# A decoder layer on eight cores: transfers reordered in the ramp, and the second normalisation split three and one with ScalarE applying it

## The diff under test

Three things. The loads: the last group of input weights and the second block of output weights are issued behind the first trip of the running sums and the store of the head decays, not ahead of them, and in the turns the later broadcasts and the reload of x are issued behind the placing of the decays. The ramp: the low and high splits of groups 3 and 4 move behind the work of the first turns on ScalarE and VectorE, ScalarE starts the convolution of block 4 one turn ahead (before its `Silu` of the gate), and GpSimd does the second decay of turn 0 ahead of a difference. The second normalisation: it takes tiles 0 to 2 together and then tile 3, VectorE computes the factor and an offset, and ScalarE applies them with one activation a tile; `weight_rows(1)` moves behind the first quantised product's operands, and `first_low(2)` and `first_low(3)` each move one wait later.

```diff
             sp.wait_ge(ld_x[1], 16)
-            for g, (c0, n) in enumerate(GROUPS):
+            def channels_in(g):
+                c0, n = GROUPS[g]
                 sp.dma_start(raw_win[g], winT[:, c0:c0 + n].rearrange("(k p) n -> p k n", p=P)).then_inc(ld_win[g], 16)
+
+            for g in range(4):
+                channels_in(g)
...
             wout_in(0)
-            wout_in(1)
             sp.wait_ge(c32d, 1)
             cums_out(0)
             cums_in(0)
             cums_out(1)
             sp.wait_ge(hed, 1)
             sp.dma_start(spread, heads_e).then_inc(sp_w, 16)
+            channels_in(4)
+            wout_in(1)
             cums_in(1)
...
-                if i == 0:
-                    sp.wait_ge(subd, 2)
-                    cums_in(2)
-                if i == 1:
-                    sp.wait_ge(subd, 4)
-                    cums_in(3)
-                if i == 3:
-                    sp.wait_ge(subd, 6)
-                    sp.dma_start(xc, x).then_inc(ld_res, 16)
                 if 1 <= n < NX - 1:
                     wout_in(n + 1)
...
                         sp.dma_start(placed_m[u % 3][r, :, r].rearrange("p x t h -> p x (t h)"), v[r]
                                      ).then_inc(placed[u % 3], 16)
+                if i == 0:
+                    sp.wait_ge(subd, 2)
+                    cums_in(2)
+                if i == 1:
+                    sp.wait_ge(subd, 4)
+                    cums_in(3)
+                if i == 3:
+                    sp.wait_ge(subd, 6)
+                    sp.dma_start(xc, x).then_inc(ld_res, 16)
...
@@ GpSimd, in the turns
                     decay(n, 1)
+                if n == 0:
+                    decay(n, 2)
                 if c < NX:
                     pool.wait_ge(cin, c + 3)
                     difference(c)
-                if 0 <= n < NX:
+                if 1 <= n < NX:
                     decay(n, 2)
@@ ScalarE
             conv_out(2)
-            win_split(3)
             conv_out(3)
...
                 if i == -1:
+                    wout_scaled(n)
+                    win_split(3)
                     win_split(4)
+                    conv_in(c + 3)
                 elif c < NX:
-                    conv_in(c + 2)
+                    if i:
+                        conv_in(c + 2)
                     conv_out(c + 2)
...
-            root(slice(0, TH), 3)
+            root(slice(0, 3), 3)
+
+            def normalized(tt):
+                nc.scalar.activation(zn[:, tt, :], xc[:, tt, :], ACT.Identity, bias=nb[:, tt:tt + 1],
+                                     scale=rn[:, tt:tt + 1]).then_inc(zr, 1)
+
+            act.wait_ge(nbr, 1)
+            for tt in range(3):
+                normalized(tt)
+            root(slice(3, TT), 4)
             weight_high(5)
-            root(slice(TH, TT), 4)
+            act.wait_ge(nbr, 2)
+            normalized(3)
@@ VectorE, second normalisation
             weight_rows(0)
-            first_low(2)
             dve.wait_ge(ssq, 1)
             root_of(ps[:, 7, 0:TT], slice(0, TT), 1.0 / DIN)
-            first_low(3)
+            first_low(2)
             refined(rs, slice(0, TT), 2)
...
+            def offsets(t):
+
+                nc.vector.scalar_tensor_tensor(out=nb[:, t], in0=mv[:, t, 0], scalar=-1.0, in1=rn[:, t],
+                                               op0=ALU.mult, op1=ALU.mult).then_inc(nbr, 1)
 
             residual(0)
-            link(residual(1))
+            residual(1)
+            link(residual(2))
             spread_of(0)
-            link(spread_of(1))
-            root_of_pair(0)
-            third = own.mark(residual(2))
-            refined(rn, slice(0, TH), 3)
-            normalized(0)
-            normalized(1)
-            fourth = own.mark(residual(3))
-            own.wait(third)
-            spread_of(2)
-            own.wait(fourth)
+            spread_of(1)
+            link(spread_of(2))
+            root_over(range(3))
+            first_low(3)
+            refined(rn, slice(0, 3), 3)
+            own.wait(own.n)
+            offsets(slice(0, 3))
+            link(residual(3))
             link(spread_of(3))
-            root_of_pair(2)
-            largest_z(0)
-            largest_z(1)
-            refined(rn, slice(TH, TT), 4)
-            normalized(2)
-            normalized(3)
-            weight_rows(1)
-            largest_z(2)
-            largest_z(3)
+            root_over(range(3, TT))
+            refined(rn, slice(3, TT), 4)
+            own.wait(own.n)
+            offsets(slice(3, TT))
+            for tt in range(TT):
+                largest_z(tt)
...
+                    weight_rows(1)
                     dve.wait_ge(wsb, 1)
                     gated_linear(0)
```

More of the change, by code:

```diff
@@ L122, in decoder_layer @@
         rn = sb("rn", [P, TT])
+        nb = sb("nb", [P, TT])
         xn = sb("xn", [P, 2 * KD * L], BF16)
@@ L333, in decoder_layer @@
         zr = sem("zr")
+        nbr = sem("nbr")
         t2 = sem("t2")
@@ L721, in gate_silu, with wout_scaled @@
                 nc.scalar.activation(gs[:, q % 3], ps[:, 1, :], ACT.Silu).then_inc(gsd, 1)
+            def wout_scaled(n):
+                act.wait_ge(ld_wout[n % 2], 16 * (n // 2 + 1))
+                nc.scalar.activation(wout_h[:, n, :], wst[:, n % 2], ACT.Identity,
+                                     scale=nw[:, n:n + 1]).then_inc(wout_high, 1)
             for i in TURN:
@@ L1069, in spread_of, with root_over @@
                 return nc.vector.bn_stats(st6[:, tt, :], xc[:, tt, :])
-            def root_of_pair(tt):
-                for t in (tt, tt + 1):
+            def root_over(tiles):
+                for t in tiles:
                     ins = nc.vector.bn_aggr(mv[:, t, :], st6[:, t, :])
                 link(ins)
[L1075 to L1079, removed]
+                t = slice(tiles[0], tiles[-1] + 1)
+                root_of(mv[:, t, 1], t)
+            def offsets(t):
+                nc.vector.scalar_tensor_tensor(out=nb[:, t], in0=mv[:, t, 0], scalar=-1.0, in1=rn[:, t],
+                                               op0=ALU.mult, op1=ALU.mult).then_inc(nbr, 1)
             residual(0)
-            link(residual(1))
+            residual(1)
+            link(residual(2))
             spread_of(0)
-            link(spread_of(1))
-            root_of_pair(0)
-            third = own.mark(residual(2))
-            refined(rn, slice(0, TH), 3)
-            normalized(0)
-            normalized(1)
-            fourth = own.mark(residual(3))
-            own.wait(third)
-            spread_of(2)
-            own.wait(fourth)
-            link(spread_of(3))
-            root_of_pair(2)
-            largest_z(0)
-            largest_z(1)
-            refined(rn, slice(TH, TT), 4)
-            normalized(2)
-            normalized(3)
-            weight_rows(1)
-            largest_z(2)
-            largest_z(3)
+            spread_of(1)
[6 more added lines that the diff above has]
+            link(residual(3))
+            link(spread_of(3))
+            root_over(range(3, TT))
[4 more added lines that the diff above has]
+                largest_z(tt)
             for lin in range(2):
```

## What the kernel has to compute

```python
h = layernorm(x)                                   # x: 4 x 512 tokens x 512
proj = h @ in_proj_w.T                             # gate, xBC, dt
xBC = silu(causal_conv4(xBC)); dt = softplus(dt + dt_bias)
y = ssd(x * dt, dt * A, B, C) + D * x              # state-space mixer, 64 heads of 16
hg = y * silu(gate)
x = x + (rmsnorm(hg) * norm_w) @ out_proj_w.T
z = layernorm(x)                                   # the second normalisation
a = smooth_quant_linear(z, guw)                    # smoothing needs the largest |z| of each column
x = x + smooth_quant_linear(silu(a_gate) * a_up, dnw)
z = layernorm(x)
for e in range(8):                                 # 8 experts, top-p weights
    x += w[:, e] * (silu(z @ gate_w[e].T) * (z @ up_w[e].T)) @ down_w[e].T
```

## Where the time went without the edit

| | |
|---|---|
| time, median of 3 runs | 488.96 us (488.04 to 514.68) |
| profiled execution, its own time | 489.11 us |
| its span, slowest core (core 7) | 487.6 us |
| spans of the cores | 481.4 to 487.6 us |
| 0 to 25 us: PE / DVE / ACT busy | 9.25 / 12.64 / 9.21 us |
| 25 to 62 us: PE / DVE / ACT / POOL busy, granted clock | 34.77 / 30.30 / 26.29 / 19.41 us, 0.91 |
| 62 to 130 us: PE / DVE busy, granted clock | 65.11 / 60.22 us, 1.00 |
| 162 to 182 us: PE / DVE / ACT busy, granted clock | 11.24 / 16.52 / 5.53 us, 0.81 |
| 182 to 231 us: PE / DVE busy, granted clock | 31.79 / 38.69 us, 0.67 |
| 231 to 487 us: PE busy, granted clock | 253.10 us, 1.00 |

### Its profile

The page is one execution under the profiler, slowest core; times in us unless marked ns, Lnnn a source line. Parts: engine busy times, 40 slices in busy tenths (PEclk is TensorE's granted clock), DMA queues, the critical chain, the costliest instruction groups (busy, mean ns, idle before and its releaser), DMA issues.

```text
span 487.6 us, 9465 instructions; the slowest of 8 cores (481.4 to 487.6 us)
## 1 busy us (share of the span) xinstructions
PE 436.1 (89%) x3298; PEld 303.6 (62%) x3298; DVE 339.2 (70%) x512; ACT 242.6 (50%) x325; POOL 89.1 (18%) x100
## 2 busy tenths in 40 slices
PE   0798999999999935757999999999999999999997
PEld 0565665566664524333885885867858778587683
DVE  3677989989877879786386686573875838838131
ACT  1569556565543425652475554463553636636020
POOL 5456444545421003012600000000000000000000
PEclk9998899999999966757999999999999999999999
DMA  5976757453477922010698478475584765843001
GB/s 122 295 206 156 128 146 170 104 173 94 103 150 231 307 96 87 1 44 1 194 284 252 136 202 278 138 218 201 177 271 135 231 226 139 272 115 125 2 1 43
DMA packets 59775, 76.23 MB, mean 156 GB/s; under 512 B 6544, under 2 KB 43920, under 8 KB 59344
## 3 DMA queue, kind: packets, MB, share of 16 engines
q1 hardware_dynamic: 58576, 75.51, 53.8%
q10 hardware_dynamic: 1152, 0.12, 0.2%
HBM read 70.50 MB, written 0.92 MB: 146 GB/s over the span
## 4 chain that ended last, share of the span: by engine, by line
PE 63%; DVE 12%; issue 7%; ACT 6%; DMA 6%; SPq 2%; POOL 2%; DVEq 1%; POOLq 0%; ACTq 0%
PE ps L1310 18%; PE ps L1312 18%; PE ps L1311 18%; PE ps L1466 3%; DMA spread_c<-in_upT 2%; SPq L484 2%; DMA room<-decays 1%; DMA spread_c<-cums 1%; PE ps L1553 1%; DMA cums<-worka 1%; DVE win L944 1%; DVE wsc L1140 1%; PE ps L1453 1%; PE ps L1450 1%; PE ps L1535 1%
## 5 line engine op out<-in xcount | busy, mean ns | idle before, releaser
L1310 PE MATMUL ps<-bT,win 128*128 128x256 bf16 x256 | 70.1, 274 | 0.1
L1312 PE MATMUL ps<-bT,win 128*128 128x256 bf16 x256 | 70.1, 274 | 0.0
L1311 PE MATMUL ps<-cT,win 128*128 128x256 bf16 x256 | 70.1, 274 | 0.0
L1310 PE MATMUL ps<-bT,worka 128*128 128x256 bf16 x256 | 69.8, 273 | 0.0
L1311 PE MATMUL ps<-cT,worka 128*128 128x256 bf16 x256 | 69.8, 273 | 0.0
L1312 PE MATMUL ps<-bT,workb 128*128 128x256 bf16 x256 | 69.8, 273 | 0.0
L1290 DVE TENSOR_TENSOR gs<-cacc,ps 128x512 f32<-128x512 f32 x32 | 21.8, 681 | 56.6 <-ACT cacc L825 56.4
L825 ACT ACTIVATE cacc<-ps 128x512 f32<-128x512 f32 x32 | 18.8, 588 | 64.0 <-PE ps L1312 64.0
L817 ACT ACTIVATE xn<-gs 128x512 bf16<-128x512 f32 x32 | 20.1, 629 | 59.0 <-DVE gs L1290 56.7
L1293 DVE TENSOR_TENSOR spread_c<-gs,xn 128x512 bf16<-128x512 f32 x32 | 22.7, 708 | 27.0 <-ACT xn L817 27.0
L1273 DVE TENSOR_TENSOR workb<-room,worka 128x1024 bf16<-128x1024 f32 x32 | 37.4, 1221 | 2.8 <-ACT worka L647 2.8
(11 more groups left out here) (274 smaller groups left out, 974.3 us busy)
## 6 DMA issues: line engine op xcount, KB each, us to landing
room<-in_downT SPq DMA_DIRECT2D x32, 512.0 KB, 5.1
room<-in_gateT SPq DMA_DIRECT2D x30, 512.0 KB, 4.7
room<-in_upT SPq DMA_DIRECT2D x30, 512.0 KB, 5.3
room<-in_winT SPq DMA_DIRECT2D x4, 1024.0 KB, 14.6
spread_c<-cums SPq DMA_DIRECT2D x16, 256.0 KB, 5.4
room<-decays SPq DMA_DIRECT2D x64, 64.0 KB, 2.7
et<-spread SPq DMA_DIRECT2D x8, 448.0 KB
wst<-in_woutT SPq DMA_DIRECT2D x8, 256.0 KB, 7.3
```

Source lines behind the costliest of these rows:

```text
L1310: nc.tensor.matmul(dst, wh, mh, start=first, stop=False)
L1311: nc.tensor.matmul(dst, wh, ml, start=False, stop=False)
L1312: return nc.tensor.matmul(dst, wl, mh, start=False, stop=last)
```

## Forecast, written ahead of the run

The prediction took VectorE and waits, not TensorE, to set the pace in the ramp and second normalisation. From 488.6 us it took 1 us for the ramp and 2 us for the normalisation: 485.6 us, range 482.8 to 488.6.

## Measured

Change in run time: +0.56%.

The changed kernel takes 492.11 us, median of 6 runs (489.4 to 492.63), against 488.89 us before; the ratio is 1.0056, 95% interval 1.0039 to 1.0072. It is slower by about half a per cent: within 2%, but on the other side of the forecast and outside its range. Some runs of either kernel come out some per cent longer whatever the change (514.68 us above is one), and the ratios leave them out where the medians do not.

A forecast was written before the change was run, and what follows sets the result against it.

The forecast's parts named there:

- the ramp: 25 to 62 us: earlier sums and GpSimd operands against a lost VectorE filler; net 1 us saved, between 2 saved and 1 lost.
- the normalisation: Second normalisation, 162 to 182 us: 3.2 us off VectorE's path, about 1.2 us comes back, net 2 us saved.
- keep their work: Mixer's turns and experts, where TensorE is busy nearly all the time: work unchanged, no term in the sum.
- The slower side: Turn 0's decays and second sums land late behind 1.25 MB; turn 1's mask slips 3 to 4 us; about 490.5 us.
- the first link: Start of the ramp: first running sums, without gate weights ahead of them, come some 3 us earlier.
- the lost filler: Ramp: group 3's 2.28 us split no longer runs while TensorE projects block 4; VectorE may idle and split later.

## Afterwards

### Why the prediction was wrong

It forecast 485.6 us, 1 us from the ramp and 2 us from the normalisation, counted down from 488.6 us (the measured median before was 488.96). The kernel takes 492.11 us against 488.89, ratio 1.0056 (1.0039 to 1.0072).

**The main cause was left out of the sum.** The prediction said that the mixer's turns "keep their work" and gave no price to the new order of transfers inside them. The work is the same, but each of two 1 MB broadcasts of running sums now goes out right ahead of the 448 KB of decays for the next head group. Those decays reached VectorE 13.15 us after their issue on the slowest core; VectorE waited 3.83 us, TensorE 4.17 us, and the products after that wait ran at half clock (1.90 us for 1.03). One turn took 20.1 us on that core where the kernel before takes 13.5, and 16.5 to 19.3 us on four others (14.5 to 15.5 before). With only this order put back the changed kernel took 489.11 us (ratio to before 0.9997); with only this order put into the kernel before, that one took 492.64 us (1.0068). With the broadcasts still behind the placing, but behind the next decays too, it was 489.54 us (1.0007). That settles the place: the order of the small, awaited transfer and the large one that nobody awaits yet. In the mean of the cores the decays of head group 2 landed 11.0 us after their issue with the broadcast right ahead of them, 8.7 us with it right behind, and 7.0 us in the kernel before, where they were 5.0 to 9.0 us early. The Trainium skill, page "DMA: Bandwidth & Descriptors", section "Queues, rings and completion order", says that on each DMA engine the descriptors of one issuer are consumed in ring order; the late landing behind the 1 MB (11.0 us in the mean, 8.7 with the two swapped) agrees with it.

**The slower side named the wrong transfers.** The strongest way to a slower kernel was to be the decays of group 0 and the second sums, late behind the two moved loads in the ramp. A longer wait of VectorE for the decays of group 0 did appear (0.53 to 3.10 us by core, 0 to 1.16 before), yet the ramp as a whole ended at the same time: head group 2 started at 61.3 us in the mean against 61.2. Decays queued behind bulk was the right mechanism, but it cost its time in the turns, with the decays of groups 2 and 3, and not in the ramp.

**The ramp: the first link right, the gain nil.** The sums were to come 3 us earlier, and GpSimd's first difference did start 3.0 us earlier (36.05 against 39.06 us, slowest cores). Of this, 1 us was to reach the end. None did: head group 2 started at 61.3 us in the mean, 61.2 before. By the rows, VectorE's wait for group 0's decays and the splits, now one piece of 5.86 us right ahead of the mask of group 1, used it up; that mask starts at 60.3 us in the mean, 58.7 before. The forecast had named the lost filler and priced it too low. How the loss divides between the wait and the splits is not shown, as no run puts the splits back alone. With the loads and the order inside the turns both put back, the first difference started at 38.3 us in the mean again, and the time was the same within the measurement (ratio 1.0002, against 0.9997 with the loads left behind).

**The normalisation: the right mechanism, a term of 2 us that measured 0.8.** VectorE did lose the two pairs of applications and the reduction. The way from the sum of squares to the column maxima became 1.4 us shorter, and 0.6 to 0.7 us came back in the first quantised product: the reduction with the two small operations behind it takes 1.77 us where the wait was 1.28. The forecast gave back 1.2 us of 3.2; 2.4 us came back. The rows name most of it: a low split of 1.23 us now stands inside the chain, where the next pair's residual used to fill the wait for the root, and the way to the first residual is only 0.7 us shorter for it; the last tile's root is a wait of 0.77 us; the first quantised product takes 0.7 us more; and the rest, some 0.4 us, is of the size of the two offsets and the waits ahead of them. This division is a reading of rows, and no run tested its terms one by one. Alone on the kernel before, the new normalisation took 489.07 us, ratio 1.0002 (0.9982 to 1.0021): nothing that can be measured.

### What to carry to other kernels

When transfers of one issuer change places, list for each small transfer that somebody waits for what stands ahead of it in the queue, and when its reader comes; a large one that isn't due for two turns belongs behind it. Do this for the steady stages too, where a page shows the engine at 90% and more. In the kernel before the decays were there 5.0 to 9.0 us early and no wait showed them at all. The changed order alone was enough to use that up, and then the halved clock added 2.45 us to a wait of 4.17 us. On eight cores, sum the gain of a stage against the spread of the slowest core: 0.8 us of a real gain could not be told from none.

### What the runs showed of the hardware

A 448 KB broadcast from HBM landed 9.4 to 13.2 us after its issue, mean 11.0 us, when it was issued right behind a 1 MB broadcast (the changed kernel, eight cores); 7.4 to 9.8 us, mean 8.7, when it went right ahead of it; and 5.7 to 8.0 us, mean 6.5, when the 1 MB had gone out long before. The same program hits this on some cores and not on others: in one execution of the changed kernel the turn took 13.7 us on two cores and 20.1 us on a third.

After TensorE had stood for 4.17 us in the changed kernel, its products from 85.48 to 90.90 us ran at the lower of its two levels (1.2 GHz of 2.4): the granted clock was 0.50 from 85.4 to 91.0 us and 0.68 from 84 to 100 us, against 1.00 in the kernel before. From 98 to 104 us it was 1.00 again.
